# Token rows of the expert tiles fetched from ScalarE's queue instead of SyncE's

## The diff under test

Token rows of tiles 0 to 3 are still issued by SyncE. Those of tile k + 4 are issued by ScalarE, behind the GELU of tile k, with the row number read there and the same two waits ahead of the issue. ScalarE waits once for the tables, the scattered rows and the zero rows before its first copy. SyncE goes on with the weights alone from tile 4 on.

```diff
             def load_tile(k):            # SyncE
                 row = sp.value_load(row_tab[0:1, k:k + 1], ...)
                 ...
-                positive(sp, s["xt_read"], k - U + 1)
-                positive(sp, s["numbered"], k - U + 1)
                 sp.dma_start(xt[:, k % U, :], xs_rows[bass.ds(row, P), :]).then_inc(s[f"xt_in{k % U}"], 16)
 ...
             for k in range(2, TILES):
                 load_w12(k)
-                load_tile(k)
+                if k < U:
+                    load_tile(k)
 ...
+            def load_tile(k):            # ScalarE
+                row = act.value_load(row_tab[0:1, k:k + 1], min_val=0, max_val=SPARE + (NE - 1) * P)
+                act.wait_ge(s["xt_read"], k - U + 1)
+                act.wait_ge(s["numbered"], k - U + 1)
+                act.dma_start(xt[:, k % U, :], xs_rows[bass.ds(row, P), :]).then_inc(s[f"xt_in{k % U}"], 16)
+
             def e_step(k, before, behind):
                 if behind is not None:
                     e_ext(behind)
                 e_gelu(k)
-
+                if k + U < TILES:
+                    load_tile(k + U)
+
+            act.wait_ge(s["tables"], 1)
+            act.wait_ge(s["scattered"], 16 * NT)
+            act.wait_ge(s["zeros_out"], 16 * PADS)
             e_ext(0)
```

## The computation

```python
h = _layernorm(x, axis=-1) * (1 + ca) + sa
x = x + ga * _L0_attn_ref(h, ...)          # state-space scan and dense layer
h = _layernorm(x, axis=-1) * (1 + cb) + sb
x = x + gb * _L0_ffn_ref(h, ...)

def _L0_ffn_ref(x, w1s, w2s, w3s, W1, W2, W3, Wg):
    xf = x.reshape(-1, C)
    shared = geglu(xf, w1s, w2s, w3s)      # (gelu(x @ w1) * (x @ w2)) @ w3
    idx = jnp.argmax(xf @ Wg, axis=-1)
    for e in range(N_EXPERTS):
        y = geglu(xf, W1[e], W2[e], W3[e])
        final = final + jnp.where((idx == e)[:, None], y, 0.0)
    return shared + final
```

## Baseline

| | |
|---|---|
| Time, median of 3 | 841.51 us (839.57 to 841.69) |
| Profiled execution | 841.12 us, span 839.3 us |
| Busy over the span | TensorE 83%, VectorE 80%, ScalarE 59%, GpSimd 47% |
| Expert stage, 704 to 818 us | of 114.00 us: PE busy 109.60, PE weight load 108.17, ScalarE 38.68, VectorE 38.13 |
| DMA in the expert stage | 69% of the 16 DMA engines' time, 211 GB/s |
| Chain that ended last, whole span | SyncE's queue 10% |
| Chain, 738 to 747 us | L372 34.7%, issue 19.6%, L382 17.4%, L376 14.8%, L369 14.7% |

### One profiled run, no edit

One profiled execution on the slowest core, in us unless ns is written; L12 is line 12 of the kernel. 1 busy time (PEld: TensorE's weight loads), 2 busy tenths in 40 slices (PEclk: granted clock), 3 DMA queues, 4 the chain that ended last, 5 costly groups with the idle time before them and its releaser, 6 DMA issues.

```text
span 839.3 us, 9791 instructions
## 1 busy us (share of the span) xinstructions
PE 697.1 (83%) x2686; PEld 377.2 (45%) x2686; DVE 667.9 (80%) x748; ACT 495.9 (59%) x964; POOL 391.4 (47%) x268
## 2 busy tenths in 40 slices
PE   4738669989987998899799879988888758999990
PEld 2312224335443443444354434334334336999990
DVE  4399999999999999999989999998996264333335
ACT  4587657777687767777766777673552333333320
POOL 2044554566456546745564565456556002343331
PEclk9759979999999999999999999999999969999996
DMA  7156886468575846665674767458877205777746
GB/s 208 46 165 145 173 153 154 110 141 178 128 156 141 172 122 139 164 143 137 138 171 120 157 137 166 124 137 171 176 151 160 100 4 176 226 217 241 209 149 200
DMA packets 113270, 128.11 MB, mean 153 GB/s; under 512 B 9063, under 2 KB 66618, under 8 KB 113217
## 3 DMA queue, kind: packets, MB, share of 16 engines
q1 hardware_dynamic: 110944, 123.27, 60.9%
q0 software_dynamic: 2272, 4.22, 1.4%
HBM read 100.82 MB, written 27.09 MB: 152 GB/s over the span
## 4 chain that ended last, share of the span: by engine, by line
DVE 31%; PE 24%; ACT 18%; SPq 10%; issue 10%; POOL 4%; DMA 2%; DVEq 0%; POOLq 0%; ACTq 0%
DVE hs L1284 12%; DVE bx L1275 8%; ACT da L983 7%; PE bank L593 5%; PE bank L672 5%; SPq L372 4%; POOL hc L462 3%; PE bank L658 3%; DVE a_or_experts L1163 2%; SPq L369 2%; DVE prod_c L1199 2%; SPq L376 2%; SPq L382 2%; PE bank L582 2%; PE bank L666 1%
## 5 line engine op out<-in xcount | busy, mean ns | idle before, releaser
L462 POOL TENSOR_TENSOR hc<-hs,bcs 128x1024 f32<-128x1024 f32 x128 | 301.4, 2355 | 278.4 <-DVE bx L1275 259.0
L1284 DVE TENSOR_TENSOR_SCAN hs<-da,bx 128x1024 f32<-128x1024 f32 x128 | 292.4, 2284 | 3.5
L672 PE MATMUL bank<-hc,ident 128*128 128x512 f32 x512 | 250.3, 619 | 36.2 <-POOL hc L462 36.2
L672 PEld LDWEIGHTS bank<-hc,ident 128*128 128x128 f32 x512 | 95.5, 195 | 169.7 <-issue 107.4
L983 ACT ACTIVATE da<-dt,neg_a 128x510 f32<-128x510 f32 x256 | 163.1, 708 | 8.8 <-DVE dt L1180 4.6
L1275 DVE TENSOR_TENSOR bx<-keep,bcs 128x1024 f32<-128x1024 f32 x128 | 157.7, 1232 | 6.4 <-DVE hs L1284 0.5
L939 ACT ACTIVATE act_c<-bank 128x512 f32<-128x512 f32 x64 | 38.1, 595 | 80.3 <-PE bank L593 80.1
L473 POOL DMA_INDIRECT xs_rows<-h_tok,slot x32 | 39.3, 1229 | 69.0 <-DVE slot L1250 57.4
L501 POOL DMA_INDIRECT ys_rows<-hs,row_idx x39 | 38.0, 975 | 65.1 <-DMA ys_rows<-hs,row_idx 38.1
L766 PE MATMUL bank<-hs,a_or_experts 128*128 128x128 f32 x472 | 59.2, 275 | 0.0
L766 PEld LDWEIGHTS bank<-hs,a_or_experts 128*128 128x128 f32 x472 | 55.7, 192 | 0.0
(11 more groups left out here) (202 smaller groups left out, 953.1 us busy)
## 6 DMA issues: line engine op xcount, KB each, us to landing
bcs<-bc_rows SPq DMA_DIRECT2D x128, 512.0 KB, 5.2
a_or_experts<-in_L_ffn_W SPq DMA_DIRECT2D x86, 256.0 KB, 6.0
xs_rows<-blank SPq DMA_DIRECT2D x56, 258.0 KB, 5.8
xs_rows<-blank SPq DMA_DIRECT2D x8, 322.5 KB, 6.9
hs<-xs_rows SPq DMA_DIRECT2D x39, 64.5 KB, 3.1
x_all<-in_L_attn_hidden_states SPq DMA_DIRECT2D x8, 256.0 KB, 5.3
keep<-ys_rows SPq DMA_DIRECT2D x8, 256.0 KB, 5.5
out<-x_all SPq DMA_DIRECT2D x8, 256.0 KB, 3.7
```

Of the source, the lines that this page charges most:

```text
L462: pool.tensor_tensor(hc[:, n % RING_P], hs[:, n % RING_H], bcs[:, n % RING_C, 1].unsqueeze(1).broadcast_to([P, H, GT]), ALU.mult)\
L672: last = mm(Y[h][:, :], ident[:, :], hc[:, n % RING_P, h, :], start=False, stop=(n == NS - 1))
L1284: dve.tensor_tensor_scan(hs[:, n % RING_H].rearrange("p h t -> p (h t)"), da[:, n % RING_A].rearrange("p h b t -> p (h b t)"), bx[:, :], 0 ...
```

## Measured

Change in run time: -0.48%.

| | before | after |
|---|---|---|
| Time, median of 20 each | 841.34 us | 837.68 us |
| Ratio | | 0.9952 (95% interval 0.9934 to 0.997) |
| Profiled execution | 841.12 us, span 839.3 us | 833.64 us, span 831.9 us |
| Transpose of tile 2 to the last copy of a result | 819.37 - 706.29 = 113.08 us | 811.87 - 703.69 = 108.18 us |

The account below looks back on a forecast made before the run. The prediction took TensorE, at 2.79 us a tile, to become the expert stage's only bound. Of 5.2 us lost to late rows, about 4.7 us would come back from 841.34 us, giving 836.8 us, range 833.5 to 841.0.

Parts of the forecast that it names:

- The main cause: Expert stage: SyncE, at 2.71 us a tile against TensorE's 2.79 us, has no spare time; late token rows cost 5.2 us.
- A step that missed: Expert stage: TensorE waits for token rows, each time after a SyncE issue of about 1 us instead of 0.34 us.
- ScalarE's cost: Behind ScalarE's GELU: the table read and issue add about 1.1 us a tile and just fit into 1.30 us idle.
- the strongest way to a slower kernel: On ScalarE: read and issue take 2 us or more, 3.1 us a tile, 6 us lost, 848 us; chance of slower 0.14.
- The rest of the sum: Expert stage: 5.2 us lost by transpose distances, not the 3.6 us of idle matmul rows; about 4.7 us taken back.
- The allowance of 0.5 us for bursts of weight traffic: Expert stage: bursts of weight traffic keep part of the 5.2 us loss, so the gain is about 4.7 us.

## Looking back

### Why the prediction was right, and where two steps of it missed

**The main cause, as forecast: SyncE had no time to spare, and token rows were what it was late with.** The measure here is the stretch of the expert stage from the third tile's transpose to the last copy of a result: 113.08 us before, 108.18 us after, and 107.84 us where no step has a gap. Before the change SyncE issued the rows of tile 4 (the fifth of 39) at 709.51 us and those of tile 38 at 809.01 us, 99.5 / 34 = 2.93 us a tile: 2.71 us of regular work, plus issues that now and then took up to 1 us longer and table reads that now and then took about 0.35 us longer. TensorE needs 2.79 us a tile where nothing is late. The difference over 34 tiles is 4.6 us, and the stage lost 5.2 us against its gap-free length. With the rows issued by ScalarE, SyncE's own work is 1.60 us a tile and it waits 1.19 us a tile for free weight buffers; TensorE then ran at 2.79 us for all 35 steps from the fourth tile on. The kernel went from 841.34 to 837.68 us, ratio 0.9952; the forecast was 836.8 us, a gain of 4.7 us, inside the interval of 2.5 to 5.6 us.

**A step that missed: the waits do not each follow a long issue.** The forecast said that TensorE waits for rows each time after an issue on SyncE of about 1 us. The largest wait, of the sixth tile, followed none:

```profile
711.88 0.27 PE L761 MATMUL bx<-ident,hs 128*128 128x128 f32 x1
...
712.24 0.34 SPq L382 DMA_DIRECT2D hs<-xs_rows  x1
...
716.20 0.33 PE L761 MATMUL bx<-ident,hs 128*128 128x128 f32 x1 [1.36 <-DMA hs<-xs_rows]
```

Its rows were issued at 712.24 us, only 2.4 us before TensorE was ready for them at 711.88 + 2.79 = 714.67 us, and landed 716.20 - 712.58 = 3.6 us after the issue had ended, where 2.8 us was the median. So 1.5 of the 5.2 us were lost to a slow landing of rows that had been issued too shortly ahead, and the near agreement of 4.6 and 5.2 us is in part chance. From that tile to the last one SyncE fell 4.7 us behind, the time from issue to transpose shrank from 4.0 to 2.9 us, and TensorE lost 3.6 us. Giving SyncE time, or the rows another issuer, moves their issue further ahead and cures both parts: with one table read less on SyncE the same tile's rows were issued 715.92 - 711.46 = 4.5 us ahead and no step waited. Why that landing was slow is open.

**Relief of SyncE is enough, without ScalarE.** With the rows left on SyncE, behind the weights as before, and only the read of the expert's number (0.76 us) taken away, so that each tile took the weights of expert k modulo 8, the same stretch had no gap either, 107.84 us against 113.08 us, and the kernel took 836.97 us beside 842.82 us. A queue of the rows' own was not needed for the gain. The Trainium skill, page "DMA: Bandwidth & Descriptors", section "Issuing engines are not separate DMA queues", says that starting transfers from several engines saves only the sequencer time of starting them. The trace agrees: with 0.76 us of that time spared in each tile and no second engine issuing, the stretch lost nothing.

**What is late counts as much as how late.** Swapping the order on SyncE, rows ahead of weights, without taking any work away, brought the stretch to 110.97 us in its trace, while the kernel's time could not be told from before (840.52 us beside 842.82 us, ratio 0.9944 to 1.0019): the rows gained lead once, and TensorE waited for them again from the sixteenth tile on. With the change in place and a table read and a small transfer put back on SyncE, it averaged 2.86 us a tile, still slower than TensorE, and the kernel kept most of its gain (838.84 us beside 842.82 us; 1.0 us lost, and that behind late stores). What is left on SyncE then is weights, which are needed one step after the rows of their tile. With one more small transfer, 3.35 us a tile, the lead was used up and the kernel took 853.16 us beside 841.43 us. From the fifth tile to the last the loss is what the issuing engine falls behind, less what the time from issue to use shrinks; that is bookkeeping, whatever made each wait. Before: 4.6 us behind, from 2.4 to 2.9 us between issue and transpose, 5.1 us lost. Order swapped: 4.2 us behind, from 4.7 to 3.6 us, 3.1 lost. Heaviest load, for the weights: 19.3 us behind, from 7.7 to 3.5 us, 15.0 lost.

**The other step that missed: ScalarE's cost.** The forecast put 1.1 us of table read and issue behind the GELU, into 1.30 us of idle time, where it "just fits", and saw in this the strongest way to a slower kernel. In fact ScalarE's idle time ahead of the next copy stayed at 1.30 us, and its issue began 733.88 - (733.14 + 0.60) = 0.14 us after the GELU ended and took 0.35 us; in 33 of the 35 tiles it began 0.13 to 0.17 us after it, in two 0.43 us. The read does not show as time behind the GELU. The Trainium skill, page "Perfetto Trace Analysis", section "Sequencer Loop", describes a sequencer that puts an engine's instruction into a queue and goes on reading; a read that runs beside the GELU fits both. Behind the GELU about 0.5 us of the 735.03 - 733.74 = 1.29 us up to the next copy are used, so the slower outcome was further off than its price suggested.

**The rest of the sum.** The forecast took the loss from the distance between transposes, 5.2 us, and not from TensorE's idle rows, 3.6 us. That was the better reading: the stretch became 4.9 us shorter. The allowance of 0.5 us for bursts of weight traffic was not needed in the steady part. In the profiled execution 1.6 us were lost at the start of the stage, where the granted clock stood at 0.50 to 0.51, the level of 1.2 GHz, from 701 to 704 us, after 1.43 us of idle time on TensorE. Four other executions did not show it, two of them with the same ScalarE program and one of these after 1.39 us of idle time. Not settled is why an issue on SyncE now and then takes about 1 us instead of 0.34 to 0.38 us; no run was aimed at that.

### What to carry to other kernels

Compare the average time that an issuing engine needs per tile, table reads and occasional long issues included, with the pace of the engine that it feeds; two rates that are equal on paper leave no room for the irregular issues. Then ask how long before its use each transfer is issued, and compare that with the slowest landing: the one needed first and issued last is the one that makes the engine wait. Moving it away or taking its issuer's time for another transfer away gave nearly the same here (108.18 and 107.84 us), moving it ahead in the order less (110.97 us), and with it gone the issuer could be slower than its consumer, 2.86 against 2.79 us a tile, at little cost. The distance between like instructions of the fed engine was a better measure of the loss here than its idle rows.

### What was not expected of the hardware

- A table read and an issue added nothing to ScalarE's idle time or TensorE's steps: on SyncE they are about 1.1 us of a tile, on ScalarE the issue started 0.14 us after the GELU and its idle time ahead of the next copy did not change (1.30 us).
- An issue on SyncE is not constant: 0.34 us as a rule, and up to 1.43 us in the kernel before (median of the weight issues 0.36 us). In the kernel after, where SyncE waits for buffers in every tile, none took more than 0.57 us; with one read less it waited too, and a pair took up to 2.45 us. So the waiting alone does not explain it, and the cause is open.
- A transfer of 128 rows of 2 values, 1.0 KB, took SyncE as long to issue as one of 64.5 KB: 0.34 us both (medians 337 and 338 ns).
